# A new order for the head of a fused attention and FFN kernel, and for the linear map of its second-to-last pair

## The edit

The loads of x for pairs 0 and 1 and of the three tables are issued by ScalarE instead of SyncE. SyncE issues two chunks of the mask first, then the condition matrices of pairs 0 and 1, for which there are two tiles now. TensorE works `cond_y(1)` behind `count_clear(0)` and no longer ahead of `odd_correlation(0)`. The rows of pair 0 are taken from PSUM in two halves, and the first subtraction reads one half from PSUM. VectorE and ScalarE have another order in the head, `add_bias(0)` and `store_x1(0)` are moved from the head and step 1 into the first body (steps 5 and 7), and the dummy matmuls have other counts. In the body of pair 14 the linear map is laid out so that all its 16 halves are done in steps 5 to 15; the last body's first four steps hold no half, its own halves are spread over steps 4 to 14, and its `add_linear` comes at step 0 instead of step 4. Nine small tiles share a place with `odd`.

```diff
-                    wait(sp, y_mm, pair)
-                sp.dma_start(cond[rows_of(b), rows_of(b)], cond_w[v]).then_inc(cond_in, 16)
+                    wait(sp, y_mm, pair - 1)
+                sp.dma_start(cond[pair % 2][rows_of(b), rows_of(b)], cond_w[v]).then_inc(cond_in[pair % 2], 16)
...
             sp.dma_start(tok[:], itok.rearrange("(a n) -> a n", a=1)).then_inc(tok_in, 16)
-            load_x(0)
-            sp.dma_start(eye[:], t_eye).then_inc(eye_in, 16)
-            sp.dma_start(fwd_in[:], t_fwd).then_inc(fwd_land, 16)
+            load_mask(0)
+            load_mask(1)
             sp.wait_ge(tok_in, 16)
-            sp.wait_ge(pool_const, 1)
-            load_cond(0, 0)
-            load_cond(0, 1)
-            sp.dma_start(inv_in[:], t_inv).then_inc(inv_land, 16)
+            sp.wait_ge(pool_const, 2)
+            for pair in range(2):
+                load_cond(pair, 0)
+                load_cond(pair, 1)
+            load_mask(2)
+            load_mask(3)
+            load_w(0)
+            load_mask(4)
             sp.dma_start(coef[:], coeff.rearrange("(a n) -> a n", a=1).broadcast_to([P, B])).then_inc(const_in, 16)
             sp.dma_start(bias2[:], b2).then_inc(const_in, 16)
-            load_x(1)
-            for t in range(4):
-                load_mask(t)
-            load_cond(1, 0)
-            load_cond(1, 1)
-            load_w(0)
-            load_mask(4)
             load_w(1)
...
+            def halves_at(p, s):
+                if p == LAST:
+                    return {4: [0], 5: [1, 2], 6: [3], 7: [4, 5], 8: [6], 9: [7, 8], 10: [9], 11: [10, 11], 12: [12],
+                            13: [13, 14], 14: [15]}.get(s, [])
+                if p == LAST - 1:
+                    return {5: [0, 1], 6: [2], 7: [3, 4], 8: [5], 9: [6, 7], 10: [8], 11: [9, 10], 12: [11],
+                            13: [12, 13], 14: [14], 15: [15]}.get(s, [])
+                return [s - 5] if s >= 5 else []
+
             def linear_at(p, s):
-                if s < 4:
-                    if p > 0:
-                        for h in ([11], [12], [13], [14, 15])[s]:
-                            linear(p - 1, h)
-                elif p == LAST:
-                    for h in {5: [0, 1], 6: [2, 3], 7: [4, 5], 8: [6, 7], 9: [8, 9], 10: [10, 11], 11: [12, 13],
-                              12: [14, 15]}.get(s, []):
-                        linear(p, h)
-                elif s > 4:
-                    linear(p, s - 5)
+                if s < 4 and 0 < p < LAST:
+                    for h in ([11], [12], [13], [14, 15])[s]:
+                        linear(p - 1, h)
+                for h in halves_at(p, s):
+                    linear(p, h)
...
             spectrum(0)
-            cond_y(1, lin)
+            keep_warm(3, dif[1][:, 0, :], warm[:])
             pe.wait_ge(table_sb, 4)
             odd_correlation(0)
-            keep_warm(8, dif[1][:, 0, :], warm[:])
+            keep_warm(4, dif[1][:, 0, :], warm[:])
             count_clear(0)
-            keep_warm(12, dif[1][:, 0, :], warm[:])
+            cond_y(1, lin)
+            keep_warm(4, dif[1][:, 0, :], warm[:])
             transpose_x1(0)
...
-            evac_y(0)
+            load_x(0)
+            act.dma_start(eye[:], t_eye).then_inc(eye_in, 16)
+            act.dma_start(fwd_in[:], t_fwd).then_inc(fwd_land, 16)
+            act.dma_start(inv_in[:], t_inv).then_inc(inv_land, 16)
+            load_x(1)
+            act.wait_ge(y_mm, 1)
+            nc.scalar.activation(y[0][:, HALF:L], ab[:, 1, :], ACT.Copy).then_inc(y_half, 1)
+            act.wait_ge(odd_sb, 1)
+            nc.scalar.activation(y[0][:, 0:HALF], ab[:, 0, :], ACT.Copy).then_inc(y_sb, 1)
             evac_folded(0)
-            convert(0)
-            convert(1)
             squares(0)
             convert(2)
             evac_y(1, lin)
-            convert(3)
+            exponentials(0)
             weights_high(0)
-            exponentials(0)
-            weights_high(1)
             xt_high(0)
             load_x(2)
+            weights_high(1)
             weights_high(2)
...
-                    if s == 1 and p == 0:
+                    if s == 7 and p == 0:
                         store_x1(0)
...
+            convert(0)
             folds(0)
-            for t in range(4):
-                convert(t)
+            convert(1)
             screen(0)
+            convert(3)
+            make_x1(0)
             folds(1)
-            make_x1(0)
+            xt_low(0)
             weights_low(0)
-            xt_low(0)
             weights_low(1)
             weights_low(2)
-            add_bias(0)
...
+                    if p == 0 and s == 5:
+                        add_bias(0)
...
-                    if s == 4 and o >= 0:
+                    if s == (0 if p == LAST else 4) and o >= 0:
                         add_linear(o)
```

More of the change, by code:

```diff
@@ L111, in adaln_attn_ffn @@
         eye = sb("eye", [P, P], F32)
-        cond = sb("cond", [P, P], F32)
+        cond = [sb(f"cond{q}", [P, P], F32) for q in range(2)]
         coef = sb("coef", [P, B], F32)
@@ L140, in adaln_attn_ffn @@
         amax_cols = sb("amax_cols", [P, PAIRS + 1], F32)
[L141 to L144, removed]
+        wsc, magic = sb("wsc", [P, 1], F32), sb("magic", [P, 1], F32)
+        amax, amax_all, zero, rest, quot, xsc, inv_scale, both32 = (
+            over("odd", name, [P, 1], F32, 32 * i) for i, name in enumerate(
+                ["amax", "amax_all", "zero", "rest", "quot", "xsc", "inv_scale", "both32"]))
+        both = over("odd", "both", [P, 1], BF16, 32 * 8)
         fwd_in = over("h2t", "fwd_in", [P, 4 * QT], F32)
@@ L177, in adaln_attn_ffn @@
         x_in_s = [sem("x_in0"), sem("x_in1")]
-        cond_in = sem("cond_in")
+        cond_in = [sem("cond_in0"), sem("cond_in1")]
         w_in = [sem(f"w_in{k}") for k in range(KC)]
@@ L196, in adaln_attn_ffn @@
             sem, ["last_part_sb", "wq_act", "first_rnd", "rnd_sb", "acc_sb", "last_acc"])
+        y_half = sem("y_half")
         warm_sb, odd_sb, fold_sb, other_sb, gap_sb, clear_sb, flag_sb, top_sb, x1_sb, xb_sb, general = map(
@@ L218, in load_mask @@
                 sp.dma_start(ring_i[:, t % R, :], mask_chunks[t]).then_inc(mask_in[t % R], 16)
-            def load_x(pair):
-                sp.dma_start(x[pair % 2][:], x_rows[pair]).then_inc(x_in_s[pair % 2], 16)
             def load_cond(pair, b):
@@ L253, in _ @@
             load_mask(6)
+            load_w(3)
             sp.dma_start(bias_row[:], bias.rearrange("(a n) -> a n", a=1).broadcast_to([P, L])).then_inc(bias_in, 16)
-            sp.dma_start(wsc[:], w_scale.rearrange("(a n) -> a n", a=1).broadcast_to([P, 1])).then_inc(scale_in, 16)
-            load_w(3)
             load_mask(7)
@@ L263, in _ @@
             load_w(7)
+            sp.dma_start(wsc[:], w_scale.rearrange("(a n) -> a n", a=1).broadcast_to([P, 1])).then_inc(scale_in, 16)
             for p in range(PAIRS):
@@ L301, in cond_y @@
                 pe.wait_ge(x_in_s[m % 2], 16 * (m // 2 + 1))
-                pe.wait_ge(cond_in, 32 * m + 32)
+                pe.wait_ge(cond_in[m % 2], 32 * (m // 2 + 1))
                 if m > 1:
@@ L306, in cond_y @@
                 for i in range(2):
-                    mm = pe.matmul(dst[:, i, :], cond[:], x[m % 2][:, i * HALF:(i + 1) * HALF], start=True, stop=True)
+                    mm = pe.matmul(dst[:, i, :], cond[m % 2][:], x[m % 2][:, i * HALF:(i + 1) * HALF], start=True, stop=True)
                 mm.then_inc(y_mm, 1)
@@ L311, in fold_transposed @@
                 pe.wait_ge(fold_sb, n + 1)
-                if n != 1:
-                    pe.wait_ge(y_sb, n + 1)
+                pe.wait_ge(y_sb, n + 1)
                 for c in range(4):
@@ L391, in linear @@
                     mm.then_inc(lin_mm, 1)
-            def linear_at(p, s):
-                if s < 4:
-                    if p > 0:
-                        for h in ([11], [12], [13], [14, 15])[s]:
-                            linear(p - 1, h)
-                elif p == LAST:
-                    for h in {5: [0, 1], 6: [2, 3], 7: [4, 5], 8: [6, 7], 9: [8, 9], 10: [10, 11], 11: [12, 13],
-                              12: [14, 15]}.get(s, []):
-                        linear(p, h)
-                elif s > 4:
-                    linear(p, s - 5)
+            def halves_at(p, s):
[6 more added lines that the diff above has]
+                return [s - 5] if s >= 5 else []
+            def linear_at(p, s):
+                if s < 4 and 0 < p < LAST:
[3 more added lines that the diff above has]
+                    linear(p, h)
             pe.wait_ge(warm_sb, 1)
-            keep_warm(14, dif[1][:, 0, :], warm[:])
+            keep_warm(16, dif[1][:, 0, :], warm[:])
             cond_y(0)
-            keep_warm(12, dif[1][:, 0, :], warm[:])
+            keep_warm(8, dif[1][:, 0, :], warm[:])
             pe.wait_ge(table_sb, 2)
             fold_transposed(0)
-            keep_warm(4, dif[1][:, 0, :], warm[:])
```

(23 more changed lines are left out.)

## The program it belongs to

```python
def attn(x):                                    # x is [32, 64, 1024]
    f = rfft(x); corr = irfft(f * conj(f))      # autocorrelation along the last axis
    weights, delay = top_k(corr, 6)
    return sum_k softmax(weights)[k] * roll(x, -delay[k])

x = x + attn(einsum('bct,bcd->bdt', x, weights[condition]))
h = einsum('bsi,oi->bso', x, W) + b \
    + coeff * einsum('bsi,bio->bso', x, 2 * mask - 1)     # mask: [32, 1024, 1024] int32
q = clip(round(h / scale), -127, 127)                     # scale from the largest |h| of all
x = x + bf16(q @ w_int.T) * bf16(scale * w_scale) + bias
```

## The kernel as it stood

| What | Value |
|---|---|
| time, median of three runs | 492.63 us (492.49 to 495.95) |
| the profiled execution's own time | 494.74 us |
| its span | 492.9 us |
| TensorE busy | 466.2 us, 95% |
| VectorE, ScalarE busy | 317.3 us, 317.2 us |
| moved by DMA | 173.36 MB, mean 352 GB/s |
| DMA share of the chain that ended last | 5% |
| one run of L533 (ScalarE), L772 and L779 (VectorE) | 1113, 1279 and 1225 ns |

### Its profile

How to read it: one execution, slowest core, us unless ns; L and a number is a source line. 1 busy time by engine, 2 the same in 40 slices (tenths; PEclk the granted TensorE clock), 3 DMA queues, 4 the chain that set the end, 5 groups by cost and what they waited for, 6 DMA issues and landing times.

```text
span 492.9 us, 6334 instructions
## 1 busy us (share of the span) xinstructions
PE 466.2 (95%) x2220; PEld 327.5 (66%) x2228; DVE 317.3 (64%) x465; ACT 317.2 (64%) x383; POOL 2.8 (1%) x11
## 2 busy tenths in 40 slices
PE   8667999999999999999999999999999989999996
PEld 3335777777777777777777777777777768544442
DVE  1375748484848484847575757575757564578886
ACT  1358676767676767676767685858585848256562
POOL 1000000000000000000000000000000000000000
PEclk9798999999999999999999999999999999999999
DMA  6999899999999999999999999999999993784344
GB/s 221 408 395 409 319 375 386 404 399 395 366 408 380 405 393 406 385 387 387 406 375 405 380 405 385 403 381 400 381 397 328 373 393 148 301 339 172 128 172 170
DMA packets 50557, 173.36 MB, mean 352 GB/s; under 512 B 8274, under 2 KB 8402, under 8 KB 50386
## 3 DMA queue, kind: packets, MB, share of 16 engines
q1 hardware_dynamic: 46482, 158.18, 83.1%
q10 hardware_dynamic: 4032, 14.68, 7.7%
HBM read 157.11 MB, written 15.73 MB: 351 GB/s over the span
## 4 chain that ended last, share of the span: by engine, by line
PE 78%; DVE 8%; DMA 5%; issue 3%; SPq 2%; DVEq 1%; ACT 1%
PE dif L368 20%; PE lin L385 11%; PE lin L386 10%; PE lin L387 10%; PE dif L476 5%; PE ab L307 5%; DVE y L742 4%; DMA ring_i<-in_mask 4%; PE ab L344 3%; PE lin L476 3%; PE ab L476 3%; PE dif L298 2%; DVE h2t L784 2%; PE ab L330 1%; PE ab L351 1%
## 5 line engine op out<-in xcount | busy, mean ns | idle before, releaser
L526 ACT ACTIVATE ring<-ring_i 128x1024 fp32r<-128x1024 int32 x160 | 165.2, 1053 | 16.7 <-DMA ring_i<-in_mask 13.4
L368 PE MATMUL dif<-ring,xs 128*128 128x512 f32 x512 | 171.6, 418 | 0.3 <-issue 0.3
L368 PEld LDWEIGHTS dif<-ring,xs 128*128 128x128 f32 x512 | 91.1, 190 | 21.4 <-issue 7.5
L385 PE MATMUL lin<-w_hi,xw 128*128 128x512 f32 x256 | 102.8, 401 | 1.7 <-DVE h L779 1.7
L386 PE MATMUL lin<-w_lo,xw 128*128 128x512 f32 x256 | 101.0, 395 | 0.0
L387 PE MATMUL lin<-w_hi,xs 128*128 128x512 f32 x256 | 100.7, 393 | 0.0
L765 DVE TENSOR_SCALAR ring<-ring_i 128x1024 fp32r<-128x1024 int32 x96 | 65.0, 687 | 8.8 <-DMA ring_i<-in_mask 8.3
L385 PEld LDWEIGHTS lin<-w_hi,xw 128*128 128x128 f32 x256 | 48.5, 189 | 17.8 <-DVE h L779 7.6
L387 PEld LDWEIGHTS lin<-w_hi,xs 128*128 128x128 f32 x256 | 48.6, 190 | 11.0
L386 PEld LDWEIGHTS lin<-w_lo,xw 128*128 128x128 f32 x256 | 48.6, 190 | 10.4
L488 ACT ACTIVATE y<-ab 128x1024 f32<-128x1024 f32 x15 | 15.4, 1028 | 57.0 <-PE ab L307 57.0
(11 more groups left out here) (97 smaller groups left out, 459.1 us busy)
## 6 DMA issues: line engine op xcount, KB each, us to landing
ring_i<-in_mask SPq DMA_DIRECT2D x256, 512.0 KB, 6.9
x<-in_x ACTq DMA_DIRECT2D x14, 512.0 KB, 6.8
x_scratch<-y ACTq DMA_DIRECT2D x14, 512.0 KB, 6.8
back<-x_scratch SPq DMA_DIRECT2D x14, 512.0 KB, 9.9
out<-back SPq DMA_DIRECT2D x14, 512.0 KB, 2.6
w_raw<-in_w2t SPq DMA_DIRECT2D x8, 512.0 KB, 14.2
x<-in_x SPq DMA_DIRECT2D x2, 512.0 KB, 4.4
w_words<-in_wqt SPq DMA_DIRECT2D x1, 1024.0 KB, 8.1
```

The source lines that it names most:

```text
L368: mm = pe.matmul(dif[par][:, i, :], lhs, ring[:, t % R, i * HALF:(i + 1) * HALF], start=(c == 0), stop=(c == KC - 1))
L385: pe.matmul(lin[:, i, :], xw[:, k, :], w_hi[:, k, cols], start=(k == 0), stop=False)
L526: nc.scalar.activation(ring[:, t % R, :], ring_i[:, t % R, :], ACT.Copy, scale=2.0, bias=-1.0)\
```

## Forecast, written ahead of the run

TensorE was taken to set the pace between head and end; in the head, pair 0's chain of small steps, then the DMA. 492.6 less 6.5 for head and first body, nothing for end or clock: 486.1 us, range 482.5 to 490.0.

## On the chip

New time over old: 0.9898, so faster.

The changed kernel took 488.59 us (median of six runs, 487.87 to 488.97), the kernel before 493.94 us in as many runs beside it (492.49 to 496.22; the first three gave the 492.63 us of the table). The ratio is 0.9898 with a 95% interval of 0.9875 to 0.9922: 5 us less, 1.0%. The profiled execution took 488.55 us and has a span of 486.8 us, 6.1 us less than that of before. That of before was itself one of the slower runs (494.74 us, 2.1 us above the median of its three), so the two traces differ by more than the times.

The account below looks back on a forecast made before the run.

Parts of the forecast that it names:

- The way: Whole kernel: faster, likeliest 486.1 us; faster by over 1% 0.64, within 1% 0.32, slower by over 1% 0.04.
- the head: Loads and pair 0's steps ahead of the loop: 6.5 us gained there and in the first body.
- the end: Last pair's linear map: TensorE still waits 1.11, 1.28 and 1.23 us; nothing gained, within 1 us either way.
- The start of the loop: Before the first body: second pair's product moved gives some 6.5 us, halved copy about 0.5; start near 23.5 us.
- the chain: Small steps for pair 0 ahead of the loop: the correlation can start some 6.5 us sooner.
- The DMA's term: First 16 us, 266 GB/s at a share of 0.76: issuing from two queues at once gives back 3 to 4 us.
- 1.6 us more to spare from 48 us: Stretch from 48 us: the DMA's share of 0.90 shows 1.6 us more to spare.
- four bare steps: Last body's start: with these ahead, TensorE still waits for scaled part, addition and sum, 1.11, 1.28 and 1.23 us.
- The clock: TensorE's clock: nothing counted for it in the forecast time.

## Review

### Why the prediction was right on the time, and where its steps failed

Forecast were 486.1 us with a range of 482.5 to 490.0; measured were 488.59 us. The way was right and the range holds. That the number came so near is in part luck: of the two terms the head was put too high and the end too low, and the errors partly cancel: 6.5 and 0 forecast, 4.66 and 1.54 in the traces, and 4.0 to 5.35 us in the times for both together.

**The main cause.** Most of the gain, 4.66 of the 6.2 us in the traces, lies in the head and the first body, and there the transfers set the pace. The eleventh chunk of the mask, the first beyond the ring's ten places, lands behind tables, x, weights and ten chunks, and the first body's chain over ScalarE and VectorE stands behind its conversion. That conversion began at 37.39 us instead of 43.07. The change feeds the DMA sooner: the first chunks are issued at 1.15 us instead of 7.48, and 330 GB/s instead of 266 moved in the first 16 us. With the old issue order of the loads put back (and VectorE's fold of pair 0 ahead of its first conversion) the kernel took 490.56 us, 1.97 us more, although its loop started 2.91 us sooner; with 1.05 MB of loads more in the head it took 491.16 us, 2.57 us more, as 407 GB/s would have it. When the conversion began 13.78 MB had moved in the changed kernel, and 13.78 and 13.79 MB with the old issue order, whether its loop started at 23.54 or at 29.29 us (14.18 MB with 24 dummy matmuls ahead of the loop): the chunk's landing goes by the bytes rather than by the start. The page "DMA: Bandwidth & Descriptors" of the Trainium skill says in "Issuing engines are not separate DMA queues" that issuing from several engines saves only the time on the sequencer; the trace agrees, since from 16 to 31 us both kernels moved 394 GB/s and the difference in rate lies ahead of that.

**The start of the loop: forecast at 23.5 us, measured at 26.45, and worth nothing.** The first product waited for its condition matrices until 10.26 us instead of 8.04 and then took 3.60 instead of 1.95 us, at a granted clock of 0.54. But the failed step is another: that 6.5 us were "about what DMA and chain allow together", so that the chain had a share. The prediction's two terms of the DMA, 3 to 4 and 1.6 us, give only 4.6 to 5.6 us; 6.5 us was the advance of the chain. With dummy matmuls that put the start at 27.92 us the kernel took 488.46 us, as without them; with the old issue order it took 490.56 us with the start at 23.54 us and 490.14 us with the start at 29.29. Only a start at 33.19 us seems to cost something, 1.0 us, at the edge of the scatter. TensorE merely waits less when it comes later: with the old issue order its three longest waits for ScalarE and VectorE between 20 and 50 us were 4.6, 4.0 and 0.2 us with the early start, and 4.6, 0.9 and 0.2 us with the late one.

**The DMA's term: forecast 3 to 4 us from the first 16 us, and 1.6 us more to spare from 48 us; the first is about 2.** The forecast counted all of the idle share of the first 16 us, 0.24 of them or 3.8 us. The share rose from 0.76 to 0.89 only, 2.1 us; the bytes say 2.5 us (1.02 MB at 407 GB/s), and undone it costs 1.97 us, or 1.55 with the later start. The spare time behind 48 us was used: the share is 1.01 there instead of 0.90. No run prices that by itself.

**Left out of the head: ScalarE's wait for pair 0's sum with the bias.** Before the change it stood at step 1 of the first body, 2.26 us. With that sum and the store of pair 0's rows back at their old places alone the wait was 2.43 us and the kernel took 489.38 us, 0.79 us more, which is within the scatter; so the wait is shown and its price is not firm.

**The end: forecast 0 within 1 us, traced 1.54.** The step that failed is that behind four bare steps TensorE would wait as long as before for scaled part, addition and sum. It left out the last half of pair 14 and the fifth bare step, which run in the meantime: the wait was 0.77 instead of 1.70 us. With the old places of the last two pairs' linear map and of its sum put back alone the wait was 1.58 us and the kernel took 490.65 us, 2.06 us more, of which 1.44 show in the end itself.

**The clock: forecast nothing; what it did was not priced.** The granted clock rose from 0.77 to 1.00 between 16 and 31 us and from 0.90 to 1.00 from 48 us; it fell from 1.00 to 0.89 in the first 16 us, and from 0.89 to 0.80 between 31 and 48 us, where TensorE stood 4.30 us in front of `count_clear`. Over the first 64 us that is 0.92 instead of 0.89 in the mean, and no run shows what it is worth.

Issue order, bias and end, each undone alone, cost 1.97, 0.79 and 2.06 us, 4.8 in sum (4.2 with the end's own 1.44), against a gain of 4.0 (beside the 492.63 us) to 5.35 us (beside 493.94). The trace shows more to explain than the times: with the old issue order the chunk came at 39.50 and 39.72 us, in the kernel before at 43.07. These 3.4 to 3.6 us are bytes too: 15.14 MB had moved there by then, 1.36 MB more, which are 3.3 us at 407 GB/s. Some 0.52 MB of them are taken to be the store of pair 0's rows, issued at 34.04 us, ahead of the chunk's landing, and at 39.51 us or later, behind it, in the runs with the old issue order; with the sum and the store of pair 0 put back alone it was 14.19 MB. The other 0.84 MB went over SyncE's queue; which loads they are, and why they came ahead of the chunk, stays open. So does how much of it is the scatter of one execution that took 494.74 us.

### What to carry to other kernels

Where a head loads more than its ring holds, count the bytes that must pass before the first load beyond the ring, and look for the time in which the DMA is not yet fed. Here 1.02 MB more in the first 16 us, 2.5 us of transfers, were worth 1.5 to 2 us at the end, while a loop that started up to 5.75 us sooner was worth nothing. Test that with dummy work ahead of the loop and with one load more that nobody needs; the two together tell which one sets the end. A conversion that runs ahead on an engine in order holds up all that stands behind it there, also work that does not need it. And a wait must be priced against all the work that runs beside it, up to the last instruction: the forecast for the end left out three matmuls of the linear map and one step.

### What the runs showed of the hardware that was not expected

The first product of pair 0 took 3.60 us in the changed kernel after TensorE had been idle for 2.58 us, at a granted clock of 0.54, and 1.95 us in the run with 24 dummy matmuls far behind it, after an idle of 3.51 us and with the same instructions ahead of it, at a granted clock of 1.00. So at this place the clock stood at its lower level, 1.2 GHz, in one execution and at its upper, 2.4 GHz, in another. The start of the loop moves with it: where the sum of the bias and the store of pair 0's rows were put back, the product took 1.95 us too, and the loop started at 24.95 us instead of 26.45.
